# Layer 1's key weights and mask as one additive log bias per head, applied by VectorE between PSUM and the exponential

## What was changed

The multiplication by `key_w` on VectorE and GpSimd, the mask matmul and the gate in front of it are gone. Once per turn VectorE forms `key_bias`, the logarithm of the weights (the logarithm of the count plus the mask, or lambda times the prior); once per head it adds `key_bias` to the scores on their way from the PSUM bank to SBUF (`add_bias`), and ScalarE takes the exponential in place in SBUF. The two PSUM banks of layer 1's exponentials are now released by VectorE and not by ScalarE. The once-per-turn exponential of the prior on ScalarE is gone; one logarithm at setup is new. The step tables are new as well.

```diff
-FILLS = {"X": {"l0_out": 0, "l1_q": 1, "l1_k": 4, "priorT": 11, "countT": 14, "l0_v": 14, "l0_maxT": 18,
-               "l0_self_v": 25},
-         "Y": {"l0_fT": 0, "l0_xT": 0, "l0_q": 2, "l0_k": 4, "l1_unfold0": 7, "l1_unfold1": 8, "l1_attnT": 11,
-               "l0_unfold0": 11, "l1_out": 12, "l0_unfold1": 12, "l2_out": 14, "l0_attnT": 16,
-               "l3_hidden": 18, "l3_x": 19, "l1_v": 19, "l3_adapt": 21, "l1_maxT": 24, "l0_self_k": 25,
-               "l0_self_qT": 25}}
-
-TAKES = {"X": {"l0_out": 0, "l1_q": 2, "l1_k": 4, "priorT": 11, "countT": 14, "l0_v": 16, "l0_maxT": 18,
-               "l0_self_v": 25},
-         "Y": {"l0_fT": 1, "l0_xT": 1, "l0_q": 2, "l0_k": 4, "l1_unfold0": 7, "l1_unfold1": 8,
-               "l0_unfold0": 12, "l1_out": 12, "l0_unfold1": 12, "l1_attnT": 13, "l2_out": 14, "l0_attnT": 17,
-               "l3_hidden": 19, "l3_x": 19, "l1_v": 19, "l3_adapt": 21, "l1_maxT": 24, "l0_self_k": 25,
-               "l0_self_qT": 25}}
-
-MAX_STEPS = {"X": (0, 1, 1, 1, 3, 4, 5, 5, 6, 7, 8, 8, 8, 10, 13, 13),
-             "Y": (3, 3, 4, 6, 6, 7, 7, 9, 10, 10, 12, 14, 15, 16, 18, 19)}
-EXP_STEPS = {"X": (0, 0, 1, 1, 2, 3, 3, 5, 5, 6, 7, 7, 7, 8, 9, 9),
+FILLS = {"X": {"l0_out": 0, "l1_q": 1, "priorT": 11, "l1_k": 3, "countT": 14, "l0_v": 13, "l0_maxT": 17,
+               "l0_self_v": 24},
+         "Y": {"l0_fT": 0, "l0_k": 4, "l0_xT": 1, "l0_q": 2, "l1_unfold0": 6, "l1_unfold1": 6, "l1_attnT": 11,
+               "l1_out": 12, "l0_unfold0": 11, "l0_unfold1": 14, "l2_out": 14, "l3_hidden": 18, "l0_attnT": 15,
+               "l3_x": 17, "l1_v": 23, "l3_adapt": 20, "l1_maxT": 24, "l0_self_k": 25, "l0_self_qT": 25}}
+
+TAKES = {"X": {"l0_out": 0, "l1_q": 4, "l1_k": 4, "priorT": 11, "countT": 15, "l0_v": 13, "l0_maxT": 18,
+               "l0_self_v": 24},
+         "Y": {"l0_fT": 0, "l0_xT": 2, "l0_q": 3, "l0_k": 4, "l1_unfold0": 6, "l1_unfold1": 6, "l0_unfold0": 12,
+               "l1_out": 12, "l0_unfold1": 14, "l1_attnT": 13, "l2_out": 14, "l0_attnT": 16, "l3_hidden": 19,
+               "l3_x": 18, "l1_v": 23, "l3_adapt": 21, "l1_maxT": 24, "l0_self_k": 25, "l0_self_qT": 25}}
+
+MAX_STEPS = {"X": (0, 1, 1, 1, 3, 3, 4, 5, 6, 6, 7, 7, 8, 9, 12, 12),
+             "Y": (3, 3, 4, 5, 6, 6, 7, 9, 10, 11, 12, 14, 15, 16, 19, 20)}
+EXP_STEPS = {"X": (0, 0, 1, 1, 2, 3, 4, 4, 5, 5, 6, 6, 6, 7, 8, 8),
              "Y": (0, 0, 2, 2, 3, 3, 4, 4, 5, 5, 6, 6, 7, 7, 9, 9)}
 
-SUM_STEPS = {"X": (5, 13, 16, 17), "Y": (3, 5, 8, 11)}
-COPY_STEPS = {"X": (13, 21), "Y": (6, 13)}
-
-SPLIT_MAX = {"X": 16, "Y": 20}
-SPLITS = {"X": (5, 7, 8, 11), "Y": (6, 6, 9, 12)}
-
-STEP_OF = {"dense_w": 6, "key_w": 9, "x_bo": 14, "max_bias": 18, "self_wv": 22, "self_w": 23,
-               "layer_norm": 24, "ln_end": 25}
-WEIGH_LAG = 3
-
-DVE_HEADS = (0, 1, 2, 3, 7, 11)
-
-LAST_DVE_HEADS = tuple(range(H))
-
-
-def dve_heads(turn):
-    return LAST_DVE_HEADS if turn >= B else DVE_HEADS
-
-
-def weighed_before(turn, by_dve):
-
-    return sum(len(dve_heads(u)) if by_dve else H - len(dve_heads(u)) for u in range(2, turn))
+SUM_STEPS = {"X": (5, 12, 15, 18), "Y": (3, 5, 8, 11)}
+COPY_STEPS = {"X": (18, 19), "Y": (5, 11)}
+
+SPLIT_MAX = {"X": 12, "Y": 22}
+SPLITS = {"X": (5, 8, 9, 15), "Y": (6, 9, 10, 12)}
+
+STEP_OF = {"logs": 15, "key_bias": 9, "x_bo": 15, "max_bias": 18, "self_wv": 22, "self_w": 21, "layer_norm": 22,
+           "ln_end": 25}
+
+
+def biased_before(turn):
+
+    return H * sum(runs("l1_exp", u) for u in range(turn))
...
             def score_keys(t, ph, layer, e):
 
-                n = t.count(lambda i: scored_before(EXP_PARTS, i, ph) + e - 1)
-                wait(pe, exp_done, n)
+                if layer and e >= 2:
+                    wait(pe, biased, t.count(lambda i: biased_before(i) + e - 1))
+                elif not layer and e < 2 and t.runs("l1_exp"):
+                    wait(pe, biased, t.count(lambda i: biased_before(i + 1) + e - 1))
+                else:
+                    wait(pe, exp_done, t.count(lambda i: scored_before(EXP_PARTS, i, ph) + e - 1))
                 dst, at = ps_exp[:, e % 2, :], slot(e)
-                if layer:
-                    mm(dst, gate_exp[:], unlistedT[:].rearrange("p t s -> p (t s)"), start=True, stop=False)
                 for k in range(NT):
                     last = mm(dst[:, k * S:(k + 1) * S], k_stack[layer][0:ROWS_EXP, at, k * P:(k + 1) * P],
-                              q_stack[layer][0:ROWS_EXP, at, :], start=not layer, stop=(not layer or k == NT - 1))
+                              q_stack[layer][0:ROWS_EXP, at, :], start=True, stop=True)
                 last.then_inc(exp_scored, 1)
 
             def sum_values(t, ph, layer, g):
 
                 before = lambda i: scored_before(EXP_PARTS, i, ph)
                 last_head = PER_GROUP * (g + 1)
-                if layer:
-
-                    mine = sum(e in t.dve_heads() for e in range(last_head))
-                    wait(pe, weighted_dve, t.count(lambda i: weighed_before(i, True) + mine))
-                    wait(pe, weighted_pool, t.count(lambda i: weighed_before(i, False) + last_head - mine))
-                else:
-                    wait(pe, exp_done, t.count(lambda i: before(i) + last_head))
...
-                                if exp_layer:
-
-                                    wait(pe, gate_exp_ready, t.count(lambda i: i - 1))
...
             def exp(t, ph, layer, e):
-                before = lambda i: scored_before(EXP_PARTS, i, ph)
-                wait(act, exp_scored, t.count(lambda i: before(i) + e + 1))
-
-                wait(act, summed, t.count(lambda i: (before(i) + e - RING) // PER_GROUP + 1))
-                op(weights[:, e % RING, :], ps_exp[:, e % 2, :], ACT.Exp).then_inc(exp_done, 1)
+                wt = weights[:, e % RING, :]
+                if layer:
+                    wait(act, biased, t.count(lambda i: biased_before(i) + e + 1))
+                    op(wt, wt, ACT.Exp).then_inc(exp_done, 1)
+                else:
+                    before = lambda i: scored_before(EXP_PARTS, i, ph)
+                    wait(act, exp_scored, t.count(lambda i: before(i) + e + 1))
+
+                    wait(act, summed, t.count(lambda i: (before(i) + e - RING) // PER_GROUP + 1))
+                    op(wt, ps_exp[:, e % 2, :], ACT.Exp).then_inc(exp_done, 1)
...
-                    if ph == "Y" and t.runs("l1_max") and s == STEP_OF["dense_w"]:
-
-                        act.wait_ge(lists_ready, 1)
-                        act.wait_ge(lam_ready, 1)
-                        wait(act, key_w_ready, t.count(lambda i: i - 1))
-                        lam_b, neg_b = lam[:, bass.ds(t.i - 1, 1)], neg_lam[:, bass.ds(t.i - 1, 1)]
-                        op(dense_w[:], priorT[:].rearrange("p t s -> p (t s)"), ACT.Exp, bias=neg_b,
-                           scale=lam_b).then_inc(dense_w_ready, 1)
+                    if ph == "X" and t.runs("setup") and s == STEP_OF["logs"]:
+
+                        act.wait_ge(clipped, 1)
+                        op(list_bias[:], list_bias[:], ACT.Ln).then_inc(logs_ready, 1)
...
-                v.tensor_scalar(neg_lam[:], lam[:], -1.0, None, ALU.mult)
                 link(v.tensor_scalar(sparse[:], lam[:], SPARSE_THRESHOLD, None, ALU.is_ge))
-                v.tensor_scalar(dense[:], sparse[:], -1.0, 1.0, ALU.mult, ALU.add).then_inc(lam_ready, 1)
+                link(v.tensor_scalar(dense_lam[:], sparse[:], -1.0, 1.0, ALU.mult, ALU.add))
+                v.tensor_tensor(dense_lam[:], dense_lam[:], lam[:], ALU.mult).then_inc(lam_ready, 1)
...
+                dve.wait_ge(logs_ready, 1)
+                v.tensor_tensor(list_bias[:], list_bias[:], unlistedT[:], ALU.add).then_inc(list_bias_ready, 1)
...
-            def weigh(t, e):
-
-                wait(dve, exp_done, t.count(lambda i: scored_before(EXP_PARTS, i, "X") + e + 1))
-                if e == t.dve_heads()[0]:
-                    wait(dve, key_w_ready, t.count(lambda i: i - 1))
-                wt = weights[:, e % RING, :]
-                v.tensor_tensor(wt, wt, key_w[:], ALU.mult).then_inc(weighted_dve, 1)
...
-                    v.tensor_copy(flat(countT[:]), ps)
+                    v.tensor_scalar(flat(list_bias[:]), ps, 1.0, None, ALU.max).then_inc(clipped, 1)
                     v.tensor_scalar(flat(unlistedT[:]), ps, 0.0, MASKED, ALU.is_equal, ALU.mult).then_inc(done, 1)
                 elif name == "priorT":
                     wait_filled(dve, t, name)
-                    v.tensor_copy(flat(priorT[:]), ps).then_inc(done, 1)
+                    v.tensor_scalar(flat(prior_bias[:]), ps, -1.0, None, ALU.add).then_inc(done, 1)
...
-            def key_weights(t):
+            def key_biases(t):
 
                 b = bass.ds(t.i - 1, 1)
-
-                wait(dve, exp_scored, t.count(lambda i: scored_before(EXP_PARTS, i, "Y")))
-                v.tensor_scalar(gate_exp[:], ident_b[:], sparse[:, b], None, ALU.mult).then_inc(gate_exp_ready, 1)
```

(91 more changed lines are left out.)

## What the kernel has to compute

```
lam = 10 * exp(-5 * u_prev)              # one value per sequence
use_sparse = lam >= 1
scores = einsum('bhqd,bhkd->bhqk', Q, K) * scale
bias = lam * where(prior_mask, 0, -1)    # dense form: a bias on every key
dense_out = softmax(scores + bias) @ V
# sparse form: softmax over 32 listed keys of each query; a key may be listed twice
s_scores = where(index_mask, Q . K[idx] * scale, -inf)
sparse_out = softmax(s_scores) @ V[idx]
out = where(use_sparse, sparse_out, dense_out) @ Wo.T + bo
```

## Where the time went without the edit

| | |
|---|---|
| median of 3 runs | 635.87 us (631.03 to 639.63) |
| the profiled execution | 634.76 us, span 633.0 us |
| TensorE matmul busy | 494.5 us (78%) |
| VectorE busy | 462.1 us (73%) |
| ScalarE busy | 265.7 us (42%) |
| GpSimd busy | 214.6 us (34%) |
| mean granted TensorE clock | 0.918 |

### Its profile

The page is one execution under the profiler, slowest core; times in us unless marked ns, Lnnn a source line. Parts: engine busy times, 40 slices in busy tenths (PEclk is TensorE's granted clock), DMA queues, the critical chain, the costliest instruction groups (busy, mean ns, idle before and its releaser), DMA issues. The chain is left out here.

```text
span 633.0 us, 11013 instructions
## 1 busy us (share of the span) xinstructions
PE 494.5 (78%) x3320; PEld 324.1 (51%) x3342; DVE 462.1 (73%) x1166; ACT 265.7 (42%) x490; POOL 214.6 (34%) x168
## 2 busy tenths in 40 slices
PE   4548686878798878997898779987988787848674
PEld 4415364555466545673566456654665445515242
DVE  5999277668669883989398947895698759459733
ACT  1204513815481447335553646264724462531430
POOL 9701200116623471428132833265223702000102
PEclk9858778988999999989999999899999989888787
DMA  5310313042303240314130522033022300230100
GB/s 173 100 35 2 92 42 103 2 125 61 104 10 94 84 115 2 100 36 138 28 100 18 122 62 76 26 100 101 25 76 67 102 2 3 67 100 1 50 20 17
DMA packets 48720, 40.80 MB, mean 64 GB/s; under 512 B 9395, under 2 KB 48692, under 8 KB 48692
## 3 DMA queue, kind: packets, MB, share of 16 engines
q1 hardware_dynamic: 47876, 40.06, 22.8%
q10 hardware_dynamic: 816, 0.39, 0.2%
HBM read 12.72 MB, written 2.10 MB: 23 GB/s over the span
## 5 line engine op out<-in xcount | busy, mean ns | idle before, releaser
L792 ACT ACTIVATE weights<-ps_exp 128x512 f32<-128x512 f32 x256 | 143.1, 600 | 103.7 <-PE ps_exp L556 98.5
L949 DVE CUSTOM_DVE_ANT_0 ps_max<-ps_max,max_bias 128x256 f32<-128x256 f32 x256 | 100.6, 457 | 84.7 <-PE ps_max L544 84.6
L1203 POOL TENSOR_TENSOR weights<-weights,key_w 128x512 f32<-128x512 f32 x60 | 102.2, 1734 | 75.2 <-ACT weights L792 75.2
L556 PE MATMUL ps_exp<-q_stack,k_stack 100*128 100x256 bf16 x512 | 98.7, 284 | 28.1 <-DMA q_stack<-maxT 19.9
L544 PE MATMUL ps_max<-k_stack,q_stack 97*128 97x256 bf16 x512 | 99.7, 291 | 25.2 <-DVE rowmax L942 11.7
L576 PE MATMUL ps_sum<-weights,vals 128*32 128x256 f32 x1024 | 70.0, 392 | 30.0 <-DVE weights L980 20.8
L942 DVE TENSOR_REDUCE rowmax<-ps_max 128x2 f32<-128x512 f32 x128 | 82.4, 683 | 14.0 <-PE ps_max L544 14.0
L544 PEld LDWEIGHTS ps_max<-k_stack,q_stack 97*128 97x128 bf16 x512 | 46.1, 101 | 60.4 <-DVE rowmax L942 23.9
L556 PEld LDWEIGHTS ps_exp<-q_stack,k_stack 100*128 100x128 bf16 x512 | 47.3, 101 | 54.8 <-issue 17.1
L980 DVE TENSOR_TENSOR weights<-weights,key_w 128x512 f32<-128x512 f32 x68 | 66.6, 1012 | 4.8 <-ACT weights L792 4.8
L576 PEld LDWEIGHTS ps_sum<-weights,vals 128*32 128x32 f32 x1024 | 28.1, 110 | 58.6 <-issue 22.9
(11 more groups left out here) (138 smaller groups left out, 784.5 us busy)
## 6 DMA issues: line engine op xcount, KB each, us to landing
q_stack<-parts SPq DMA_DIRECT2D x96, 128.0 KB, 2.4
k_stack<-parts SPq DMA_DIRECT2D x96, 128.0 KB, 2.4
f_in<-in_fside_BxSxS SPq DMA_DIRECT2D x8, 256.0 KB, 4.1
x_in<-in_x SPq DMA_DIRECT2D x8, 256.0 KB, 4.3
wc<-in_L_cond_W SPq DMA_DIRECT2D x8, 256.0 KB, 2.7
out<-x SPq DMA_DIRECT2D x8, 256.0 KB, 2.2
w<-in_w_all SPq DMA_DIRECT2D x2, 512.0 KB, 4.9
w<-in_w_all SPq DMA_DIRECT2D x1, 1024.0 KB, 7.6
```

What stands on the lines that cost most here:

```text
L556: last = mm(dst[:, k * S:(k + 1) * S], k_stack[layer][0:ROWS_EXP, at, k * P:(k + 1) * P], q_stack[layer][0:ROWS_EXP, at, :], start=not lay ...
L792: op(weights[:, e % RING, :], ps_exp[:, e % 2, :], ACT.Exp).then_inc(exp_done, 1)
L949: last = v.tensor_tensor_reduce(scores, scores, max_bias[:, k, :], 1.0, MAX_START, ALU.add, ALU.max, rowmax[1][:, k, slot(e):slot(e) + 1])
L1203: g.tensor_tensor(wt, wt, key_w[:], ALU.mult).then_inc(weighted_pool, 1)
```

## Expected

The prediction took VectorE to bound phase X and summed 636 - 3 (VectorE's steady turns) - 8 (lighter TensorE, earlier value sums) + 1 (setup logarithm) = 626 us, with 611 to 641 in 8 cases of 10.

## On the chip

Run time went down by 5.9%.

The kernel after takes 597.55 us (median of 4 runs, 595.22 to 603.27) against 636.29 us before (4 runs, 631.03 to 639.63). The ratio is 0.941, with a 95% interval of 0.932 to 0.951: 5.9% faster. The forecast was 626 us, in a range of 611 to 641.

A forecast was written before the change was run, and what follows sets the result against it.

The forecast's parts named there:

- VectorE bounds phase X: Phase X: VectorE is the bound, busy 19.5 of the first 21 us against TensorE's 17.1.
- VectorE's own sum in phase X: VectorE in a steady turn: 4.1 - 1.9 - 1.5 - 1.2 = -0.5 us, 3 us over six turns.
- additions in place of multiplications: VectorE, steady turn: six multiplications (7.0 us) go, sixteen additions reading PSUM (11.1 us) come, +4.1 us.
- splits no longer slowed by GpSimd: VectorE, steady turn: with GpSimd silent the two layer-1 splits give back 1.9 us.
- idle filled: VectorE, steady turn: the 1.5 us it idled in the window read can be filled.
- the split moved off the path: VectorE, steady turn: the second layer-1 split moves behind the split of the maxima, saving 1.2 us.
- TensorE sheds 3.7 us a turn, and a quarter of it counts: TensorE without mask matmuls, and earlier value sums: estimated 1 us a turn over eight turns with layer 1, 8 us.
- The way to a slower kernel: Layer-1 PSUM banks released by VectorE: idle stays, handovers cost 2 us a turn, about 670 us; slower given 0.10.
- the logarithm at setup: Setup: the new logarithm costs about 1 us, once.

## Looking back

### Why the prediction was wrong

The prediction read the right bound and got the size wrong: it gave 626 us, 10 us less than before, and measured were 597.6 us, 38.7 us less. **The main cause of the measured time is a shorter VectorE path through phase X: it fell from 28.7 to 24.7 us, and over turns 2 to 7 that is 24 of the 36 us between the two traces. By edits, more than half of the gain belongs to the step tables.** The new tables on the old arithmetic took 612.1 us against 633.4, 21 us less; the new arithmetic on the old tables 626.9, 6.5 us less. Together they save more than the sum, for the most part since the old tables with the new arithmetic ran at a lower TensorE clock: with a mask matmul over zeros put back, that kernel ran at a higher clock and took 619.3 us, 14 us less than before.

**VectorE bounds phase X: right.** After the change it is busy 24.45 of 24.78 us. When a zero mask matmul was put back ahead of every layer-1 head, TensorE's extra work (3.7 us a turn, by 0.23 us a head) changed nothing in the total: 597.5 us.

**VectorE's own sum in phase X: the first step that failed.** The prediction had -0.5 us per steady turn: +4.1 for additions in place of multiplications, -1.9 for splits no longer slowed by GpSimd, -1.5 of idle filled, -1.2 for the split moved off the path. Measured were -4.07 us, in six turns 24 us instead of 3. The term furthest off is that of the additions.

- The additions were priced at a duration, 16 x 0.692 = 11.1 us. In the trace after they last 0.680 us, but start 0.60 us after the instruction in front of them, and fill 9.54 us of the path. The multiplications they replace filled 7.32: they were priced at their median, 1.165 us, and the slowest took 1.766. The difference is +2.2, not +4.1. The trace of the kernel before showed the overlap already: three maxima in a row took 1.88 us, not 3 x 0.68 = 2.04.
- The idle time was 2.61 us per phase X and not 1.5, and it fell to 0.33. The window that was read, 21 us long, lay in one of the phases with the least idle time, 1.8 us over its whole length (273.78 to 301.76 us on VectorE); two others had 3.6 and 4.0. In the kernel before VectorE's maxima waited 12.5 us in turns 2 to 7 for TensorE's score tiles, while TensorE's value sums waited 18.7 us for tiles that VectorE had yet to weight; after the change neither wait is left there. About 1 us of that goes with the place of the pass: with 16 multiplications behind the exponential, all on VectorE, 2.00 us of idle stayed; with 16 additions in front of it, on the same old tables and with a mask matmul kept, 1.05 us.
- The splits were priced rightly. With GpSimd silent they last 1.21 us; the second one's removal from the path gives another 1.13 us, what it took there when the old tables were put back.
- Two small terms were missed: the maximum with the self score fell from 0.86 to 0.19 us, and the maxima gave 0.23. The first goes with GpSimd: with GpSimd kept busy in the kernel after it took 0.6 us again.

**The step tables were credited with one split, 1.2 us a turn or 7 us in all; they were worth 21 to 29 us.** The 21 are those on the old arithmetic, the 29 those on the new (626.9 - 597.5). Nothing was given to them in the first two turns, in phase Y and in the tail. The new tables on the old arithmetic shortened phase X by 1.8 us, phase Y by 0.8 and the stretch from turn 7 to the end by 9.7 us of 156.9; the kernel after shortens the latter by 9.8. With the new arithmetic and a clock held up by the mask matmul the tables are worth 619.3 - 597.5 = 22 us. Which of their entries does it outside phase X was not tried, and that cause stays open.

**"TensorE sheds 3.7 us a turn, and a quarter of it counts": wrong in sign.** The prediction gave 8 us for a lighter TensorE and for earlier value sums. With the new arithmetic, the mask matmul's absence brought nothing on the new tables (597.5 with a matmul of its size over zeros, 597.6 without) and cost 7.6 us on the old ones (619.3 with it, 626.9 without). The lower granted clock took back what TensorE had shed: with old tables and no mask matmul it was 0.82 to 0.87 in the steady phases X and 0.96 to 0.97 in phases Y, which took 40.3 us; with the matmul it was 1.00 in every steady phase X, and phase Y took 37.7 us in the three turns where it was 1.00 there too and 39.4 in the two at 0.96. The Trainium skill, "TensorE: Matmul & The Clock Gate", Part 1, says that the half-rate state is the default and that activity releases it; these two traces agree, in that the kernel with more matmuls in phase X was the one at the full clock there. More matmuls in phase X are not enough for the phase behind it: the kernel before with all multiplications on VectorE kept its mask matmul, and its clock in phase Y was 0.89 to 0.91. What decides that was not found.

**GpSimd's silence was counted for the splits: right.** It counts through the passes that read two SBUF tiles. When GpSimd was given ten multiplications per turn on tiles that nobody reads, the split rose from 1.21 to 2.15 us, the additions stayed at 0.68, and the kernel took 608.2 us, 10.6 us more. So a silent GpSimd is worth about a quarter of the gain. Alone, with all multiplications of the kernel before moved to VectorE, it brought 8 us (625.2 against 633.4). The additions, which read one operand from PSUM, were not slowed by GpSimd at all. The Trainium skill, "VectorE: DVE Perf Modes", section "Two Vector instructions with no wait between them", names a second SBUF read interface that an instruction with two SBUF tensor inputs uses and that GpSimd shares; the 2.15 and 0.68 us agree with it.

**The way to a slower kernel, handovers of the two PSUM banks that would cost 2 us a turn, did not come.** The banks are now released by VectorE in program order, and TensorE does wait for it: 4.2 us in one phase X in six waits, 24.0 us over turns 2 to 7. VectorE, which bounds the phase, waited for no score tile in the phases X of these turns. In turns 8 and 9 it did, 7.0 us in six waits, and the stretch from turn 7 to the end still became 9.8 us shorter. The 1 us for the logarithm at setup is not visible; turn 2 starts 4.2 us earlier.

### What to carry to other kernels

Price a pass on a saturated in-order engine by the step from start to start inside a burst, and count its idle time over the whole phase between two of its own landmarks. A diff that moves steps is a change of its own, here worth more than the arithmetic: the split that left the path ahead of the instruction that the next phase waits for gave its whole time there. And work taken from an engine that is not the bound should be counted as nothing until a run shows otherwise; read the granted clock of the stretch as well.

### What the runs showed of the hardware

- Less work on TensorE can go with a lower clock and more time. The same kernel with 512 more columns of matmul per layer-1 head took 619.3 us against 626.9, at a mean granted clock of about 0.93 against 0.87 over the run; with a better order of steps both variants took 597.5 us, at 0.95 and 0.92.
- Maxima and additions of 128x512 on VectorE last 0.68 us each and start 0.60 us apart in a burst, so three take 1.88 us.
- The slowing of VectorE by GpSimd depends on where the operands lie: two SBUF inputs, from 1.21 to 2.15 us for 1024 columns and from 0.19 to 0.60 us for 32 columns; one PSUM and one SBUF input, 0.68 us with and without GpSimd at work.
- The exponential from SBUF in place took 633 ns, that from PSUM 601 ns (both 128x512): the new arithmetic costs ScalarE 0.03 us per head, while VectorE bounds the phase.
